# Attention stream on eight cores: the output projection two units earlier, its sums ahead of a maximum, evictions behind the exponential

## Chip, cores and metric

One Trainium2 chip, all eight NeuronCores. Every core runs the same program on one batch row (2048 tokens of width 1024); no data passes between cores. The time is that of the slowest core, in microseconds (us) on the device.

## What is computed

```
x  = layernorm(x)                            # per core: 2048 x 1024
s  = relu-attention block(x)                 # 16 heads, then out projection, layernorm
g  = silu(ffn(x))
x  = x + s * g

ffn: two layers of
  h   = shift_token(x)                       # second half of the columns, one token later
  q, k, v = split(h @ wqkv)                  # 8 heads of 64
  q, k = l2norm, scales, rotary_xpos         # cosines, sines
  o   = local_attention(q, k, v)             # each query: the 512 keys before it, and its own; softmax
  x   = x + o @ wo                           # output projection
  h   = layernorm(shift_token(x)) * lg + lb
  x   = x + (a * gelu(g)) @ w2,   a, g = split(h @ w1)
```

The change touches the local attention of the two layers, up to `h`.

## The kernel before

The program goes through the relu-attention, then twice (layers `l` = 0 and 1) through a *stream* of attention and a feed-forward phase. Each engine has its own queue, written out by hand and run strictly in order; semaphores (`wait_ge`, `then_inc`) are all that ties them together.

The stream goes over 16 tiles of 128 tokens. Step `a` (from -3 to 15) attends for tile `a` in eight *units*, one head each (`h` = 0 to 7, `u` = 8a + h); a full tile has five key tiles, 640 columns (tiles 0 to 3 fewer). Between the units, tiles ahead are prepared and tiles behind are finished. In a unit

- TensorE (PE, `t_tensor`) computes the scores of unit `u + 2`, with the masks (L1009, L1013), turns the attention weights of `u` (`weight_turn`, L1047) into PSUM bank 1, weighs the values with those of `u - 1` (`weigh`, L1059), and then does the side work of two slots, `hA` and `hB` (`side`): `v(a+2)` in unit 0; the two halves of `qk(a+2)` in units 1 and 2 to 3; in units 2, 4, 6 and 7 the turns of the normalised output (`o_turn`), of query and key (`qk_turn`), of the tile's input (`z_turn`) and of the layer norm's output (`h_turn`, tile a - 3); in units 6B and 7B the halves of `out_project(a-1)`.
- VectorE (DVE, `t_vector`) takes the maximum of the scores of `u + 2` (`top`, L1115), copies the turned weights (`evict`, L1110), and then does the unit's side work: `o_norm`, `l_stats`, `l_norm`, `squares`, `sines` (L1160), `residual` (L1166), which adds half of the output projection to the tile in `z`.
- ScalarE (ACT, `t_scalar`) moves the unit's side products out of PSUM (`v_evict`, `move_out`, `o_evict`, `qk_evict`, `z_evict`, `h_evict`) and then computes the exponential of unit `u + 2` (`weights`, L1228) with its row sums.
- GpSimd (POOL, `t_gpsimd`) does in each step, in this order: a cast of tile a + 3, scale and shift of the layer norm of tile a - 3 (L1339, L1344, after DVE's `l_norm`), the norm of query and key of tile a + 2 (`qk_norm`, L1351), and after DVE's sines the cosines and the sum (`rotate`, L1359, L1363). At step 14 it also issues the loads of the first feed-forward weights.
- SyncE (SP, `t_sync`) copies, after both sums of a tile, its rows one token on (L1440, L1441), for `l_stats` two steps later.

Banks: both halves of the output projection, and both halves of `qk`, use PSUM bank 0, one after the other. `v` and the four turns all use bank 2, so each waits for the eviction of the one before: `o_turn` for `v_evict`, `qk_turn` for `o_evict`, `z_turn` for `qk_evict`, `h_turn` for `z_evict`, and `v` of the next step for `h_evict` (`ht_ev`). Scores alternate between two pairs of banks.

Order inside a unit before the change: on DVE maximum, copy, side work, with `residual(a-1, 0)` at the end of unit 7 and `residual(a-1, 1)` in unit 0 of the next step (for tile 14 behind the stream, in `m_vector`); on ACT side work, then the exponential. The second half of the projection overwrites the first in bank 0, so it waits for the first sum:

```
elif t < NT - 1:
    e.wait_ge(s["d_set"], 2 * (T0 + t) + 1)
```

Of the kernel before, what the change touches and what calls it, by code (L numbers as in the profile page):

```python
# [13 lines left out]
NT = 16  # L14
# [829 lines left out]
def is_tile(t):  # L844
    return 0 <= t < NT
# [28 lines left out]
def t_tensor(e, k, l):  # L874
# [79 lines left out]
    def out_project(t, part):  # L954
        if part == 0:
            if t == 0:
                e.wait_ge(s["wo_in"], 16 * (l + 1))
            e.wait_ge(s["ot_ev"], T0 + t + 1)
            if t + 3 < NT:
                e.wait_ge(s["qc_set"], 2 * (T0 + t + 4))  # L960
            else:
                e.wait_ge(s["d_set"], 2 * (T0 + t))
        elif t < NT - 1:

            e.wait_ge(s["d_set"], 2 * (T0 + t) + 1)
        for g in range(4):
            ins = e.matmul(bank(k, out_bank(t, part)), oT[:, g, :], wo[:, g, part * 512:(part + 1) * 512],  # L967
                           start=(g == 0), stop=(g == 3))
        ins.then_inc(s["wo_mm"], 1)
# [17 lines left out]
    def side(a, slot):  # L987
        if is_tile(a + 2):
            if slot in ("0A", "0B"):
                v(a + 2, int(slot == "0B"))  # L990
            elif slot in ("1A", "1B"):
                qk(a + 2, 0, int(slot == "1B"))
            elif slot in ("2B", "3A"):
                qk(a + 2, 1, int(slot == "3A"))
        if slot == "2A" and is_tile(a - 1):
            o_turn(a - 1)
        elif slot == "4A" and is_tile(a + 1):
            qk_turn(a + 1)
        elif slot == "6A" and is_tile(a + 3):
            z_turn(a + 3)  # L1000
        elif slot in ("6B", "7B") and is_tile(a - 1):
            out_project(a - 1, int(slot == "7B"))
        elif slot == "7A" and is_tile(a - 3):
            h_turn(a - 3)

# [88 lines left out]
def t_vector(e, k, l, own, y_stats, y_finish):  # L1094
    s, b = k.sem, k.at[l]
    T0, U0 = NT * l, 128 * l
    atT, nm, sums = three(b["atT"], 2), b["nm"], three(b["sums"], 2)
    rs, on = b["rs"], b["on"]
    zt, sh, aw = three(b["z"], NT), three(b["sh"], 2), b["aw"]
    lbn = b["lbn"].rearrange("p (b c d) -> p b c d", b=2, c=2)  # L1100
    lmv = three(b["lmv"], 2)
    qk, sq, ss = b["qk"], b["sq"], three(b["ss"], 2)
    ts = b["ts"].rearrange("p (t j o r d) -> p t j o r d", t=NT, j=2, o=1, r=2)

    def evict(u):
        w = span(u // 8) * 128
        e.wait_ge(s["t_mm"], U0 + u + 1)
        if u >= 2:
            e.wait_ge(s["av_mm2"], U0 + u - 1)
        e.tensor_copy(atT[:, u % 2, 0:w], turned(k)[:, 0:w]).then_inc(s["e_set"], 1)  # L1110

    def top(u):
        w = span(u // 8) * 128
        e.wait_ge(s["s_mm"], U0 + u + 1)
        e.tensor_reduce(nm[:, u % 4:u % 4 + 1], bank(k, score_bank(u), 2)[:, 0:w], axis=AX.X, op=ALU.max,  # L1115
                        negate=True).then_inc(s["m_set"], 1)

    def o_norm(t):
        e.wait_ge(s["av_mm2"], U0 + 8 * (t + 1))
        if t >= 1:  # L1120
            e.wait_ge(s["on_set"], T0 + t)
        own.mark(e.reciprocal(rs, sums[:, t % 2, :]))
        own.settle()
        if t >= 1:
            e.wait_ge(s["ot_mm"], T0 + t)
        e.tensor_tensor(on.rearrange("p (h d) -> p h d", h=8), bank(k, 7).rearrange("p (h d) -> p h d", h=8),
                        rs.rearrange("p (h o) -> p h o", o=1).broadcast_to([128, 8, HD]),
                        ALU.mult).then_inc(s["on_set"], 1)

    def l_stats(t):  # L1130
        e.wait_ge(s[f"sh_in{t % 2}"], sh_count(l, t))
        if t >= 2:
            e.wait_ge(s["l_norm"], 2 * (T0 + t - 1))
        own.mark(e.bn_stats(lbn[:, t % 2, 0, :], zt[:, t, 0:512]))
        own.mark(e.bn_stats(lbn[:, t % 2, 1, :], sh[:, t % 2, :]))
        own.settle()
        e.bn_aggr(lmv[:, t % 2, 0:2], lbn[:, t % 2, :, :].rearrange("p c d -> p (c d)")).then_inc(s["l_var"], 1)

    def l_norm(t):
        e.wait_ge(s["l_rstd"], T0 + t + 1)  # L1140
        if t >= 1:
            e.wait_ge(s["l_set"], T0 + t)
        mu, r = lmv[:, t % 2, 0:1], lmv[:, t % 2, 2:3]
        e.tensor_scalar(aw, zt[:, t, 0:512], mu, r, ALU.subtract, ALU.mult).then_inc(s["l_norm"], 1)
        e.tensor_scalar(sh[:, t % 2, :], sh[:, t % 2, :], mu, r, ALU.subtract, ALU.mult).then_inc(s["l_norm"], 1)

    def squares(t):
        e.wait_ge(s["sq_set"], 2 * (T0 + t + 1))
        own.mark(e.reduce_sum(ss[:, 0, :], sq.rearrange("p (h d) -> p h d", h=16), axis=AX.X))
        own.settle()  # L1150
        e.tensor_scalar(ss[:, 0, :], ss[:, 0, :], 1e-24, None, ALU.max).then_inc(s["ss_set"], 1)

    def sines(t):
        e.wait_ge(s["tab_set"], 2 * (t + 1) if l == 0 else 2 * NT + 2)
        e.wait_ge(s["qk_set"], T0 + t + 1)
        q5 = qk.rearrange("p (j h r d) -> p j h r d", j=2, h=8, r=2)
        s5 = sq.rearrange("p (j h r d) -> p j h r d", j=2, h=8, r=2)
        for j in range(2):
            for r in range(2):
                e.tensor_tensor(s5[:, j, :, r, :], q5[:, j, :, 1 - r, :],  # L1160
                                ts[:, t, j, :, r, :].broadcast_to([128, 8, 32]), ALU.mult).then_inc(s["t2_set"], 1)

    def residual(t, part):
        e.wait_ge(s["wo_mm"], 2 * (T0 + t) + part + 1)
        half = zt[:, t, part * 512:(part + 1) * 512]
        e.tensor_tensor(half, half, bank(k, out_bank(t, part)), ALU.add).then_inc(s["d_set"], 1)  # L1166

    stream_free(e, k, l)
    for a in STEPS:
        if a == 0:  # L1170
            top(0)
            top(1)
        for h in range(8):
            u = 8 * a + h
            if is_tile(a):
                if u + 2 < 128:
                    top(u + 2)
                evict(u)
            if h == 0:
                if is_tile(a - 2):  # L1180
                    residual(a - 2, 1)
                if is_tile(a - 1):
                    o_norm(a - 1)
            elif h == 1 and is_tile(a - 3):
                l_stats(a - 3)
            elif h == 2 and l == 0 and a == -1:
                y_finish(13)
            elif h == 3 and is_tile(a - 3):
                l_norm(a - 3)
            elif h == 4 and is_tile(a + 2):  # L1190
                squares(a + 2)
            elif h == 7:
                if is_tile(a + 2):
                    sines(a + 2)
                if is_tile(a - 1):
                    residual(a - 1, 0)
                if l == 0 and -2 <= a <= 0:

                    if a == -2:
                        y_stats(14)  # L1200
                        y_stats(15)
                    y_finish((12, 14, 15)[a + 2])
    return residual, o_norm, l_stats, l_norm


# [5 lines left out]
def t_scalar(e, k, l, own, y_rstd):  # L1211
# [71 lines left out]
    for a in STEPS:  # L1283
        if a == 0:
            weights(0)
            weights(1)
        for h in range(8):
            u = 8 * a + h
            if h == 1 and is_tile(a + 2):
                v_evict(a + 2)  # L1290
                if l == 0 and a < 0:
                    y_rstd(16 + 2 * a)
                    y_rstd(17 + 2 * a)
            elif h == 2:
                if is_tile(a + 2):
                    move_out(a + 2, 0)
                if is_tile(a - 1):
                    o_evict(a - 1)
                if is_tile(a - 3):
                    l_rstd(a - 3)  # L1300
            elif h == 3 and is_tile(a + 2):
                move_out(a + 2, 1)
            elif h == 4 and is_tile(a + 1):
                qk_evict(a + 1)
            elif h == 5 and is_tile(a + 2):
                r_norm(a + 2)
            elif h == 6 and is_tile(a + 3):
                z_evict(a + 3)
            elif h == 7 and is_tile(a - 3):
                h_evict(a - 3)  # L1310
            if is_tile(a) and u + 2 < 128:
                weights(u + 2)
    return o_evict, l_rstd, h_evict


# [389 lines left out]
def m_vector(e, k, l, residual, o_norm, l_stats, l_norm):  # L1705
# [10 lines left out]
        e.wait_ge(s["o_mul"], i + 1)  # L1716
        e.tensor_tensor(sf[:, i % 4, :], sf[:, i % 4, :], xf[:, i % 4, :], ALU.add).then_inc(s["o_fin"], 1)

    residual(NT - 2, 1)
    o_norm(NT - 1)  # L1720
    l_stats(NT - 3)
    l_norm(NT - 3)
# [111 lines left out]
```

## Time and profile before

| | us |
|---|---|
| median of three runs | 2441.38 |
| the three runs | 2437.11, 2560.78, 2441.38 |
| the profiled execution | 2432.89 |
| its span on the slowest core | 2431.1 |
| spans of the eight cores | 2422.6 to 2431.1 |

| engine | busy us | share of the span |
|---|---|---|
| PE | 2101.7 | 86% |
| DVE | 1153.8 | 47% |
| ACT | 982.7 | 40% |
| POOL | 826.1 | 34% |

All views are of one profiled execution, on its slowest core, in microseconds from the start of the span; a duration of one instruction may be given in ns. An engine's busy share is an average over phases with different limits: in the feed-forward phases PE is nearly always busy, in the stream no engine is. A timeline row gives start, duration, engine, line and operation, output from input, shapes and count (consecutive equal instructions are merged), and in brackets how long the engine had been idle and what ended that. The granted clock is TensorE's, as a share of 2.4 GHz.

### The profile page before, as it was taken

How to read it: one execution, taken by the hardware profiler on the slowest of the kernel's cores; microseconds unless marked ns; L12 is line 12 of the kernel's file. 1: busy time of each engine (PE TensorE's matmuls, PEld its weight loads, DVE VectorE, ACT ScalarE, POOL GpSimd, SP SyncE). 2: the span in 40 equal slices, each digit the busy share in tenths (PEclk: the TensorE clock that was granted, in tenths of full speed). 3: DMA queues.
4: the chain of work that ended last, by engine and by line, in shares of the span. 5: the costliest groups of instructions: out<-in, count | busy, mean ns of one | idle time of the engine just before them, and what ended most of it. 6: DMA issues, size and time to landing. Idle time of an engine off the chain costs nothing.

```text
span 2431.1 us, 38355 instructions; the slowest of 8 cores (2422.6 to 2431.1 us)
## 1 busy us (share of the span) xinstructions
PE 2101.7 (86%) x12493; PEld 1013.7 (42%) x12720; DVE 1153.8 (47%) x1690; ACT 982.7 (40%) x1721; POOL 826.1 (34%) x633
## 2 busy tenths in 40 slices
PE   4999999999985777778999999957777789999998
PEld 2443223333233455554444444434555544444443
DVE  3414777777755667664221111136776742211235
ACT  3414776666644556553210111045665622101121
POOL 1000134554456555552520310134555425203111
PEclk9999999999996989889999999979998989999999
DMA  9504300001133200013860345300000137703458
GB/s 222 159 1 114 52 18 27 29 33 36 35 110 98 81 11 14 11 37 63 134 112 1 55 76 103 64 2 12 12 15 10 38 64 125 118 1 56 75 142 303
DMA packets 53404, 162.34 MB, mean 67 GB/s; under 512 B 6016, under 2 KB 6784, under 8 KB 52704
## 3 DMA queue, kind: packets, MB, share of 16 engines
q0 software_dynamic: 30560, 90.19, 21.0%
q1 hardware_dynamic: 20352, 61.29, 7.7%
q10 hardware_dynamic: 2304, 8.39, 0.9%
q8 instruction: 113, 1.85, 0.3%
q14 instruction: 75, 0.61, 0.1%
HBM read 199.70 MB, written 25.17 MB: 92 GB/s over the span
## 4 chain that ended last, share of the span: by engine, by line
PE 73%; DVE 9%; issue 6%; DMA 6%; ACT 5%; POOL 1%; DVEq 0%; ACTq 0%; SPq 0%; POOLq 0%
PE psum L1619 24%; PE psum L1639 10%; PE psum L572 9%; PE psum L902 6%; PE psum L559 5%; PE psum L464 5%; PE psum L967 3%; PE psum L361 2%; PE psum L579 2%; PE psum L1009 2%; DMA sh<-z 2%; DVE sq L1160 2%; DVE wst L629 2%; DMA sf<-scr_s 2%; PE psum L1047 2%
## 5 line engine op out<-in xcount | busy, mean ns | idle before, releaser
L1619 PE MATMUL psum<-h2T,w1b 128*128 128x512 bf16 x2696 | 593.3, 379 | 6.7 <-DVE z L1759 3.1
L1619 PEld LDWEIGHTS psum<-h2T,w1b 128*128 128x128 bf16 x2752 | 268.6, 98 | 327.0 <-issue 5.6
L1691 ACT ACTIVATE gel<-psum,b1g 128x512 f32<-128x512 f32 (+1 forms) x176 | 111.4, 684 | 608.7 <-PE psum L1619 608.7
L629 DVE TENSOR_SCALAR wst<-psum 128x1024 bf16<-128x1024 f32 x256 | 310.9, 1223 | 97.4 <-PE psum L559 97.3
L692 ACT ACTIVATE wst<-psum 128x1024 bf16<-128x1024 f32 x256 | 258.3, 1021 | 144.2 <-PE psum L559 144.2
L1115 DVE TENSOR_REDUCE nm<-psum 128x1 f32<-128x640 f32 (+4 forms) x256 | 188.6, 737 | 218.7 <-PE psum L1013 167.2
L572 PE MATMUL psum<-wst,va 128*128 128x512 bf16 x986 | 263.9, 382 | 17.0 <-DVE us L636 9.1
L1746 DVE SCALAR_TENSOR_TENSOR h4a<-psum,b1a,gel 128x512 bf16<-128x512 f32 x136 | 95.8, 746 | 361.8 <-ACT gel L1691 361.8
L1228 ACT ACTIVATE attn<-psum,nm 128x640 bf16<-128x640 f32 (+4 forms) x256 | 186.3, 728 | 155.6 <-DVE nm L1115 153.7
L1639 PE MATMUL psum<-w2b,h4a 128*128 128x512 bf16 x1064 | 238.7, 379 | 1.5 <-issue 0.3
L902 PE MATMUL psum<-wf,zT 128*128 128x512 bf16 x717 | 196.2, 409 | 40.4 <-ACT qk L1242 24.6
L1495 POOL DMA_DIRECT2D w1b<-w_f x88 | 48.7, 554 | 534.7 <-PE psum L1619 529.9
L1009 PE MATMUL psum<-kz,qr 128*128 128x128 bf16 (+1 forms) x752 | 130.6, 266 | 90.5 <-ACT attn L1228 90.2
L559 PE MATMUL psum<-qTa,kTa 64*128 64x512 bf16 x1024 | 175.7, 383 | 25.7 <-DVE wst L629 17.1
L771 POOL TENSOR_TENSOR qTa<-us,den 64x512 bf16<-64x512 f32 x64 | 80.9, 1264 | 275.6 <-ACT den L708 270.8
L1639 PEld LDWEIGHTS psum<-w2b,h4a 128*128 128x128 bf16 x1088 | 104.1, 98 | 133.7 <-issue 11.9
L967 PE MATMUL psum<-wo,oT 128*128 128x512 bf16 x226 | 81.1, 491 | 74.9 <-DVE z L1166 69.4
L572 PEld LDWEIGHTS psum<-wst,va 128*128 128x128 bf16 x1024 | 77.5, 97 | 152.4 <-issue 99.2
L1759 DVE TENSOR_TENSOR z<-z,psum 128x1024 f32<-128x1024 f32 x32 | 39.0, 1220 | 204.7 <-PE psum L1639 204.7
L1047 PE MATMUL psum<-ident,attn 128*128 128x128 bf16 x1120 | 116.8, 236 | 12.9 <-DVE atT L1110 12.8
L1009 PEld LDWEIGHTS psum<-kz,qr 128*128 128x128 bf16 x752 | 70.4, 107 | 123.9 <-issue 107.0
L559 PEld LDWEIGHTS psum<-qTa,kTa 64*128 64x128 bf16 x1024 | 49.8, 93 | 171.5 <-issue 165.7
(120 smaller groups left out, 2858.7 us busy)
## 6 DMA issues: line engine op xcount, KB each, us to landing
w1b<-w_f POOLq DMA_DIRECT2D x84, 512.0 KB, 5.8
w2b<-w_f POOLq DMA_DIRECT2D x22, 512.0 KB, 9.6
xr<-x SPq DMA_DIRECT2D x16, 512.0 KB, 6.5
scr_xn<-xr ACTq DMA_DIRECT2D x16, 512.0 KB, 5.1
yx<-scr_xn SPq DMA_DIRECT2D x16, 512.0 KB, 3.9
scr_s<-yx SPq DMA_DIRECT2D x16, 512.0 KB, 2.6
z<-scr_xn SPq DMA_DIRECT2D x16, 512.0 KB, 6.9
xf<-x POOLq DMA_DIRECT2D x16, 512.0 KB, 6.7
```

The costliest lines, as they stand in the source:

```text
L559: e.matmul(bank(k, 2 * (r % 3) + j), kT[rows, hp, tile_rows(t)], qT[rows, hp, c * 512:(c + 1) * 512], start=True, stop=True, tile_position ...
L572: ins = e.matmul(bank(k, 6 + j), va[:, t, g % 8, 64 * j:64 * j + 128], ws[:, i % 4, j * 512:(j + 1) * 512], start=(t == 0), stop=(t == 15))
L629: e.tensor_scalar(ws[:, i % 4, :], bank(k, 2 * (ring_item(i) % 3), 2), 0.0, None, ALU.max).then_inc(s["ev_dve"], 1)
L692: e.activation(ws[:, i % 4, :], bank(k, 2 * (ring_item(i) % 3), 2), AF.Relu).then_inc(s["ev_act"], 1)
L902: ins = e.matmul(out, zT[:, t % 2, kk, lo:lo + 128], wf[:, kk, j * 512:(j + 1) * 512], start=(kk == 0), stop=(kk == KT - 1))
L967: ins = e.matmul(bank(k, out_bank(t, part)), oT[:, g, :], wo[:, g, part * 512:(part + 1) * 512], start=(g == 0), stop=(g == 3))
L1009: return e.matmul(bank(k, score_bank(u), 2)[:, j * 128:(j + m) * 128], qr[:, a % 2, h // 2, :], kz[:, h % 2, h // 2, slot:slot + m, :], st ...
L1047: ins = e.transpose(turned(k)[:, tile_rows(j)], attn[:, u % 3, tile_rows(j)], ident)
L1115: e.tensor_reduce(nm[:, u % 4:u % 4 + 1], bank(k, score_bank(u), 2)[:, 0:w], axis=AX.X, op=ALU.max, negate=True).then_inc(s["m_set"], 1)
L1228: e.activation(attn[:, u % 3, 0:w], bank(k, score_bank(u), 2)[:, 0:w], AF.Exp, bias=nm[:, u % 4:u % 4 + 1], accum_out=sums[:, a % 2, h:h + ...
L1619: ins = e.matmul(pair[:, nch * 512:(nch + 1) * 512], w[:, kk, ag * 128:(ag + 1) * 128], h2T[:, kk, half * 1024 + nch * 512:half * 1024 + ( ...
L1639: ins = e.matmul(bank(k, pair + nch), h4_tile(b, kt)[0:rows, tile_rows(ti)], w2[0:rows, kt, nch * 512:(nch + 1) * 512], start=(kt == 0), s ...
```

## The change

`out_project(a-1)` goes from the slots 6B and 7B to 5A and 6B. DVE adds its halves ahead of the maximum of units 6 and 7 of the same step; for tile 14 this replaces the sum behind the stream. The sines go from unit 7 to unit 6, behind the copy. On ACT, products of the same unit (`o_evict` with `l_rstd`, `qk_evict`, `z_evict`, `h_evict`) are moved out behind the unit's exponential; the second `move_out` goes from unit 3 to unit 4 and stays, like the rest, ahead of it.

```diff
@@ side (PE) @@
-        elif slot in ("6B", "7B") and is_tile(a - 1):
-            out_project(a - 1, int(slot == "7B"))
+        elif slot in ("5A", "6B") and is_tile(a - 1):
+            out_project(a - 1, int(slot == "6B"))
@@ t_vector (DVE) @@
             u = 8 * a + h
+            if h in (6, 7) and is_tile(a - 1):
+                residual(a - 1, h - 6)
             if is_tile(a):
                 if u + 2 < 128:
                     top(u + 2)
                 evict(u)
             if h == 0:
-                if is_tile(a - 2):
-                    residual(a - 2, 1)
                 if is_tile(a - 1):
                     o_norm(a - 1)
...
-            elif h == 7:
-                if is_tile(a + 2):
-                    sines(a + 2)
-                if is_tile(a - 1):
-                    residual(a - 1, 0)
-                if l == 0 and -2 <= a <= 0:
...
+            elif h == 6 and is_tile(a + 2):
+                sines(a + 2)
+            elif h == 7 and l == 0 and -2 <= a <= 0:
...
@@ t_scalar (ACT) @@
-            elif h == 2:
-                if is_tile(a + 2):
-                    move_out(a + 2, 0)
+            elif h == 2 and is_tile(a + 2):
+                move_out(a + 2, 0)
+            elif h == 4 and is_tile(a + 2):
+                move_out(a + 2, 1)
+            elif h == 5 and is_tile(a + 2):
+                r_norm(a + 2)
+            if is_tile(a) and u + 2 < 128:
+                weights(u + 2)
+
+            if h == 2:
                 if is_tile(a - 1):
                     o_evict(a - 1)
                 if is_tile(a - 3):
                     l_rstd(a - 3)
-            elif h == 3 and is_tile(a + 2):
-                move_out(a + 2, 1)
             elif h == 4 and is_tile(a + 1):
                 qk_evict(a + 1)
-            elif h == 5 and is_tile(a + 2):
-                r_norm(a + 2)
             elif h == 6 and is_tile(a + 3):
                 z_evict(a + 3)
             elif h == 7 and is_tile(a - 3):
                 h_evict(a - 3)
-            if is_tile(a) and u + 2 < 128:
-                weights(u + 2)
@@ m_vector @@
-    residual(NT - 2, 1)
     o_norm(NT - 1)
```

## Rows read from the trace of the kernel before

**Rows 1.** Stretches: length, busy (instructions) of PE, PEld, DVE, ACT, POOL, PEclk, DMA.

```profile
842.00:866.00 24.00, 18.21 (x172) 12.32 (x175) 16.06 (x32) 14.14 (x32) 14.16 (x13) 0.86 0.03 12
866.00:890.00 24.00, 17.84 (x187) 12.38 (x188) 17.44 (x34) 14.45 (x33) 13.10 (x11) 0.93 0.04 13
```

**Rows 2.** Waits of 842 to 1077: waiting line, releaser, total, times, longest.

```profile
PE psum L1009 <- ACT attn L1228: 25.9, 20, 1.6
PE psum L967 <- DVE z L1166: 25.4, 10, 2.5
```

**Rows 3.** Timeline of PE: first scores matmul of units, and one `o_turn`.

```profile
831.29 0.22 PE L1009 MATMUL psum<-kz,qr 128*128 128x128 bf16 x1 [1.69 <-ACT attn L1228]
833.32 0.22 PE L1009 MATMUL psum<-kz,qr 128*128 128x128 bf16 x1
...
976.39 0.22 PE L1009 MATMUL psum<-kz,qr 128*128 128x128 bf16 x1
...
981.21 0.22 PE L1009 MATMUL psum<-kz,qr 128*128 128x128 bf16 x1
...
983.75 0.22 PE L1009 MATMUL psum<-kz,qr 128*128 128x128 bf16 x1
...
986.87 0.22 PE L1009 MATMUL psum<-kz,qr 128*128 128x128 bf16 x1
...
987.68 0.39 PE L941 MATMUL psum<-ident,on 128*128 128x128 bf16 x4
...
989.28 0.22 PE L1009 MATMUL psum<-kz,qr 128*128 128x128 bf16 x1
...
995.94 0.22 PE L1009 MATMUL psum<-kz,qr 128*128 128x128 bf16 x1 [1.60 <-ACT attn L1228]
```

**Rows 4.** Timeline of DVE: normalised output of steps 4 and 13, both layers.

```profile
840.83 0.69 DVE L1126 TENSOR_TENSOR on<-psum,rs 128x512 bf16<-128x512 f32 x1 [0.17 <-DVE rs L1122]
...
1056.26 0.69 DVE L1126 TENSOR_TENSOR on<-psum,rs 128x512 bf16<-128x512 f32 x1 [0.17 <-DVE rs L1122]
...
1694.39 0.69 DVE L1126 TENSOR_TENSOR on<-psum,rs 128x512 bf16<-128x512 f32 x1 [0.17 <-DVE rs L1122]
...
1905.56 0.69 DVE L1126 TENSOR_TENSOR on<-psum,rs 128x512 bf16<-128x512 f32 x1 [0.17 <-DVE rs L1122]
```

**Rows 5.** Timeline of DVE: sines of step 1, then operations of step 10.

```profile
792.50 1.42 DVE L1160 TENSOR_TENSOR sq<-qk,ts 128x256 f32<-128x256 f32 x4
...
981.87 0.82 DVE L1115 TENSOR_REDUCE nm<-psum 128x1 f32<-128x640 f32 x1 [1.66 <-PE psum L1013]
...
983.01 0.68 DVE L1166 TENSOR_TENSOR z<-z,psum 128x512 f32<-128x512 f32 x1
...
991.07 0.54 DVE L1144 TENSOR_SCALAR aw<-z,lmv 128x512 f32<-128x512 f32 x1
...
993.11 1.21 DVE L1149 TENSOR_REDUCE ss<-sq 128x16 f32<-128x1024 f32 x1
...
1001.51 1.42 DVE L1160 TENSOR_TENSOR sq<-qk,ts 128x256 f32<-128x256 f32 x4
```

**Rows 6.** Timeline of POOL: product of step 1, then scale and product, step 10.

```profile
788.24 1.90 POOL L1351 TENSOR_TENSOR qk<-qk,ss 128x1024 f32<-128x1024 f32 x1 [1.40 <-ACT ss L1260]
...
992.21 1.26 POOL L1339 TENSOR_TENSOR aw<-aw,lg 128x512 f32<-128x512 f32 x1 [5.58 <-DVE sh L1145]
...
997.10 1.90 POOL L1351 TENSOR_TENSOR qk<-qk,ss 128x1024 f32<-128x1024 f32 x1
```

**Rows 7.** Timeline of ACT: an exponential and `h_evict` of step 10.

```profile
982.84 0.79 ACT L1228 ACTIVATE attn<-psum,nm 128x640 bf16<-128x640 f32 x1 [3.13 <-DVE nm L1115]
...
1001.23 1.02 ACT L1233 ACTIVATE h2T<-psum 128x1024 bf16<-128x1024 bf16 x1 [1.25 <-PE psum L984]
```

**Rows 8.** End of stream: chain row of layer 0; timeline row, layer 1.

```profile
1080.70 21.95 DMA sh<-z
...
1951.17 0.69 DVE L1134 BATCH_NORM_STATS2 lbn<-z 128x6 f32<-128x512 f32 x1 [2.35 <-DMA sh<-z]
```

More of the change, by code:

```diff
@@ L1191, in t_vector @@
                 squares(a + 2)
-            elif h == 7:
-                if is_tile(a + 2):
-                    sines(a + 2)
-                if is_tile(a - 1):
-                    residual(a - 1, 0)
-                if l == 0 and -2 <= a <= 0:
[L1199 to L1202, printed above, removed]
+            elif h == 6 and is_tile(a + 2):
+                sines(a + 2)
+            elif h == 7 and l == 0 and -2 <= a <= 0:
+                if a == -2:
+                    y_stats(14)
+                    y_stats(15)
+                y_finish((12, 14, 15)[a + 2])
     return residual, o_norm, l_stats, l_norm
```

## The prediction

> **What bounds the kernel now.** I read the page first. Its chain of work that ended last runs through the big matmul phases and, twice (once for each layer), through the stream, which the change alone touches. There no engine is full, so I asked for busy time by stretches: in 24 us of the stream PE is busy 18, DVE 16 to 17, ACT and POOL 13 to 14 [rows 1]. What sets the pace is a ring of waits. The granted clock in the same rows is 0.86 and 0.93, not 1: 28% and 14% of the time TensorE stands on the lower of its two levels, 1.2 instead of 2.4 GHz.
>
> Next, the waits of ten full steps [rows 2]. In every step PE waits 2.5 us for DVE's sum (L1166) before the second half of the output projection, and twice, in units 5 and 6, about 1.3 us for an exponential (25.9 us in 20 waits). The change aims at both.
>
> Then one step in order of time. PE's scores matmuls open its units [rows 3]: 2.54, 3.12, 2.41, and so on to 995.94, which is 14.73 us for units 0 to 5, all on the upper level. Unit 6 of that step ran on the lower level; in an earlier one on the upper level it took 2.03 (831.29 to 833.32); with one more key tile I take 2.1. Unit 7, 976.39 to 981.21, took 4.82. The step at the upper level is 14.73 + 2.1 + 4.82 = 21.65 us. The measured step is longer: nine steps of layer 0 take 215.43 us, 23.94 each, and nine of layer 1 211.17, 23.46 each [rows 4]. So the lower level costs 2.29 us in a step of layer 0. At a mean clock of 0.895 it comes one and a half times a step (a step of the 0.93 kind has one such stretch, one of the 0.86 kind two): 1.5 us a stretch.
>
> **The change, part by part.**
>
> Output projection. Eight matmuls a step go from units 6 and 7 to units 5 and 6; none is added. Part 0 lands in the gap behind unit 5. Its price is nothing: PE waits there anyway for the exponential [rows 2]. Part 1 no longer waits in unit 7, because its sum is done ahead of unit 6's maximum. The 2.5 us of PE waiting go.
>
> Sums. Two of 0.68 us (983.01 in [rows 5]) go ahead of the maxima of units 6 and 7; unit 0 loses one, so the normalised output of unit 0 is ready 0.68 us earlier and unit 1 loses its wait for it. The shift copies on SP, two DMAs a step, follow the second sum and start about a unit earlier; nothing in the full steps waits for them.
>
> Sines. They go from unit 7 to the end of unit 6 on DVE, and this adds a wait: they need POOL's product of qk (L1351). POOL begins 1.14 us after DVE starts the layer norm (991.07 [rows 5], 992.21 [rows 6]) and ends the product at 999.00, 6.79 later. Before, the sines began 2.5 us after that, at 1001.51 [rows 5]. Now DVE reaches them sooner than POOL: from the layer norm it has two halves of 0.54, three maxima with copies at 1.14 each (981.87 to 983.01), the squares' 1.21 and a sum of 0.68, 6.4 us in all [rows 5], against 8.1 (below). So it waits over 1 us. Behind the waiting sines queue the second sum, the maximum and the copy of unit 7, and for these wait the exponential and PE's next transposition.
>
> ACT. Exponentials no longer queue behind evictions of the same unit: the one of unit 4 comes ahead of the three copies of `qk_evict`, for which PE's longest wait in [rows 2] is 1.6 us. But the evictions now wait for the exponential, and all turns share one bank. So the last one, `h_evict` of unit 7, comes behind an exponential that waits for the maximum that waits for the sines; and the value projection `v` of the next step waits for `h_evict` (through `ht_ev`). Before, this eviction was done (1001.23 + 1.02 [rows 7]) long before `v` wanted the bank. I take this as the new end of the ring.
>
> The new ring, from one layer norm start to the next:
> - layer norm to POOL 1.14, POOL's five products 6.79, handoff to DVE 0.15 (the maximum 981.87 + 0.82 [rows 5] to the exponential 982.84 [rows 7]): 8.08
> - sines 1.42, second sum 0.68: 2.10
> - start of the maximum to start of the exponential 0.97, the exponential 0.79: 1.76
> - `h_evict` 1.02 and handoff 0.15: 1.17
> - `v`: unit 0 is 2.54 and its side work starts 0.81 in (986.87 to 987.68 [rows 3]): 1.73
> - unit 1 without its wait, 0.81 + 1.73: 2.54
> - unit 2 as before: 2.41
> - unit 3 to the layer norm (989.28 [rows 3] to 991.07 [rows 5]): 1.79
>
> Sum 21.47 us, against 21.65. At equal clock the change gives back nearly all that it takes away.
>
> So the clock decides. From `h_turn` to `v` PE then has, in some 4 us, one group of scores, one transposition and one weighing: it is mostly idle once a step, where before it was so in units 5 and 6 and again in unit 7. One stretch on the lower level remains, 1.5 us, of which a little falls where PE waits anyway: I take 1.4. Bounds: nothing, if the clock stays up, and 2.9, two stretches, if the thinner units 5 and 6 still count as idle. The step becomes 22.87 us.
>
> The page "TensorE: Matmul & The Clock Gate" of the Trainium skill (section "HAM oscillation — how this bites in real kernels") has it that the array is throttled again by long gaps between bursts, as when each tile waits for a DMA. By that rule the gap here would leave the clock up and the step at 21.47. The rows speak against it: the clock already falls in steps whose longest wait is 2.5 us [rows 1, 2].
>
> **The sum.** Ten full steps (the tenth taken like the nine): layer 0 gains 10 x (23.94 - 22.87) = 10.7, layer 1 10 x (23.46 - 22.87) = 5.9. Steps 1 and 2 have no layer norm on POOL: there the product was ready at 790.14 [rows 6] and the sines began at 792.50 [rows 5], so they can come 2.2 earlier; I take 2 each, 4 a layer, and nothing for steps 0 and 3 (bounds: a loss of 1, the wait of the sines in step 0, and a gain of 2 each). The last two steps have no `v`, and their evictions hold nothing: of the two waits of [rows 2], 2.5 and 1.3 to 2.6, I take half, 2 a step, 4 a layer. At the end of the stream the shift copy queues behind the first feed-forward weights and lands 21.95 us later, and in layer 1 DVE waits 2.35 for it [rows 8]; issued a unit earlier, ahead of POOL's load, it lands before: 2 more. The sum moved into the last step from behind it costs nothing, DVE waits there. Together 10.7 + 5.9 + 8 + 8 + 2 = 34.6, say 35.
>
> The profiled execution took 2432.89 us, its span and 1.8 around it: 2432.9 - 35 = 2398. It lies 8.5 below the median of the runs shown, 2441.38; on that scale the forecast is 2406 us, 1.4% less.
>
> **Rivals.**
>
> A, the forecast, 2406, its own range 2390 to 2422 (0.4 us a step either way on 20 steps, the edges as they are). Chance 0.50.
>
> B, the clock stays up: the steps at 21.47 give 24.7 + 19.9, with the edges 18: 62.6, so 2379. For it: what remains idle is one stretch of two. Against: that stretch is as empty as those before. Beside it stands the page's rule above. Chance 0.25.
>
> C, two stretches a step: 21.47 + 2.9 = 24.4; the steps lose 4.6 and 9.4, the edges give 18: 2437. For it: in units 5 and 6 PE still waits for DVE, which there does squares and a sum ahead of the maximum. Against: the projection fills part of it. Chance 0.17.
>
> D, slower: the lower level holds on through `v`, units 1, 2 and the start of 3, all in the ring, 6.7 us of matmuls that would take twice as long: 28.2 a step, 2441 + 42 + 47 - 18 = 2512. It is slower than before once the lower level costs over 3.1 us a step, and by 2% from 5.6. Against it: in the rows of before all of units 1 to 3 run on the upper level. Chance 0.08.
>
> **Chances.** A change of 2%, 49 us, is about what a measurement of this kernel tells from none. Faster by more: nearly all of B and a little of A, 0.27. Slower by more: most of D, 0.06. Within 2%: 0.67. The range reaches from below B to C, 2368 to 2440, and leaves out D and B's far side.
>
> **What would show it.** In the profile after: no wait of L967 for z; units 5 and 6 without their 1.3 us waits for an exponential; DVE idle ahead of the sines, released by POOL; PE idle ahead of `v`, released by `h_evict`; steps of 22 to 23.5 us; the clock in full steps at 0.92 to 0.94. If the idle ahead of the sines is missing, POOL was not in the ring; if `v` waits for something other than `h_evict`, my last link is wrong; if the steps are 21.5 at a clock near 1, B holds.

## The result and the profile after

The changed kernel takes 2413.68 us, median of 4 runs (2411.85 to 2416.74). Its ratio to the kernel before is 0.9896, 95% interval 0.9873 to 0.992: 1.0% faster, where 1.4% was forecast (2406), and inside the range of 2368 to 2440. The sum behind the forecast is another matter: the full steps, which were to give about half of the gain, became longer. Some executions of a kernel are disturbed and take some per cent longer, so the times of kernels behind this sentence are medians of the undisturbed ones (2439.2 for the kernel before), and for the change to ACT's order alone, which has only two of those, both stand.

The profiled execution took 2414.17 us; its slowest core is core 2, span 2412.5. The page of before showed core 6. To compare like with like, the next two fences are both of core 2 (stretches as in [rows 1]: length, busy and instructions of PE, PEld, DVE, ACT, POOL, PEclk, DMA). They run from the first normalised output of layer 0 (L1126) to the fourth, from there to the thirteenth (nine full steps), and on to the last. First the kernel before:

```profile
776.47:840.18 63.71, 44.76 (x391) 27.82 (x390) 37.87 (x83) 36.25 (x92) 37.10 (x29) 0.91 0.28 92
840.18:1051.30 211.12, 160.14 (x1641) 109.66 (x1639) 149.25 (x279) 128.49 (x288) 121.03 (x100) 0.91 0.04 13
1051.30:1111.56 60.26, 42.90 (x450) 31.63 (x448) 41.63 (x77) 30.31 (x67) 23.96 (x20) 0.83 0.24 50
```

The same view of the kernel after:

```profile
777.93:833.51 55.58, 40.19 (x379) 25.12 (x379) 37.17 (x83) 36.01 (x91) 34.91 (x28) 0.95 0.35 106
833.51:1048.65 215.14, 169.53 (x1640) 110.60 (x1641) 149.33 (x279) 129.48 (x289) 121.09 (x100) 0.86 0.04 12
1048.65:1104.79 56.14, 42.60 (x456) 29.90 (x456) 41.95 (x77) 30.47 (x69) 24.80 (x20) 0.86 0.24 53
```

The middle row grew from 211.12 to 215.14 us although PE does the same work (some 1640 matmul records); they take 169.53 us in place of 160.14, and the granted clock of the stretch fell from 0.91 to 0.86. The first row lost 8.1 us, the last 4.1. The same marks on all eight cores, as means (us):

| stretch | before | after | gain | forecast |
|---|---|---|---|---|
| ahead of the full steps, layer 0 + 1 | 65.1 + 67.6 | 55.0 + 56.6 | 21.2 | 8 |
| nine full steps, layer 0 + 1 | 211.6 + 210.1 | 213.8 + 214.1 | -6.3 | 14.9 |
| last three steps, layer 0 + 1 | 58.7 + 59.9 | 55.8 + 55.6 | 7.1 | 10 |

With 0.9 lost ahead of and between these stretches, core by core the last normalised output comes 21.2 us earlier in the profiled executions. So all of the gain, and more, comes from the edges of the two streams, where 18 of 35 were forecast. (The forecast's 16.6 for ten full steps is 14.9 for nine.)

The waits of the stretch 834 to 1070 of after, core 2 (waiting line, releaser, total, times, longest), answer to [rows 2]:

```profile
PE psum L1047 <- DVE atT L1110: 24.6, 19, 2.1
DVE sq L1160 <- POOL qk L1350: 15.3, 10, 1.5
PE psum L1009 <- ACT kz L1270: 8.6, 10, 0.9
PE psum L902 <- ACT h2T L1230: 6.0, 10, 0.7
```

The two waits at which the change aims are gone: none of L967 for DVE's `z`, 25.4 us before, and none of the scores (L1009) for an exponential, 25.9 before. Three of the four rows are their successors, and two of these were forecast: DVE waits 1.5 us a step for POOL's product ahead of the sines, and PE waits for `h_evict` (L1230) ahead of `v` (L902). Between them PE's transposition (L1047) waits 2.1 us for a copy that stands on DVE behind the late sines. The fourth row is new as well and was not forecast: scores wait 0.9 us a step for `qk_evict` (L1270), which now comes behind its unit's exponential; this lies beside the ring, whose way from the layer norm to the sines goes over POOL.

One turn of the ring, core 2. DVE, from the layer norm to the maximum of unit 7:

```profile
987.87 0.54 DVE L1144 TENSOR_SCALAR aw<-z,lmv 128x512 f32<-128x512 f32 x1
...
995.93 1.43 DVE L1160 TENSOR_TENSOR sq<-qk,ts 128x256 f32<-128x256 f32 x4 [1.53 <-POOL qk L1350]
997.28 0.68 DVE L1166 TENSOR_TENSOR z<-z,psum 128x512 f32<-128x512 f32 x1
997.87 0.82 DVE L1115 TENSOR_REDUCE nm<-psum 128x1 f32<-128x640 f32 x1
```

ACT, the exponential of unit 7 and the eviction behind it:

```profile
998.84 0.79 ACT L1225 ACTIVATE attn<-psum,nm 128x640 bf16<-128x640 f32 x1 [2.84 <-DVE nm L1115]
...
999.63 1.01 ACT L1230 ACTIVATE h2T<-psum 128x1024 bf16<-128x1024 bf16 x1
```

PE, `v` of one step, the first scores of units 1, 2 and 3, and the end of the step (a trailing bracket is the idle time ahead and its releaser):

```profile
975.34 0.69 PE L1047 MATMUL psum<-ident,attn 128*128 128x128 bf16 x5 [2.09 <-DVE atT L1110]
...
976.89 3.57 PE L902 MATMUL psum<-wf,zT 128*128 128x512 bf16 x8 [0.59 <-ACT h2T L1230]
980.25 0.31 PE L1009 MATMUL psum<-kz,qr 128*128 128x128 bf16 x1
...
981.82 2.02 PE L902 MATMUL psum<-wf,zT 128*128 128x512 bf16 x8
983.67 0.22 PE L1009 MATMUL psum<-kz,qr 128*128 128x128 bf16 x1
...
986.08 0.22 PE L1009 MATMUL psum<-kz,qr 128*128 128x128 bf16 x1
...
999.24 0.69 PE L1047 MATMUL psum<-ident,attn 128*128 128x128 bf16 x5 [2.09 <-DVE atT L1110]
999.72 0.47 PE L1059 MATMUL psum<-vr,atT 128*128 128x64 bf16 x5
1000.78 0.59 PE L902 MATMUL psum<-wf,zT 128*128 128x512 bf16 x1 [0.59 <-ACT h2T L1230]
```

The reader is to compare like operations: eight 512-column matmuls take 3.57 us at 976.89 and 2.02 at 981.82; scores take 0.31 at 980.25 and 0.22 at 983.67; the transposition takes 0.69 at 975.34, and 0.44 on the upper level (925.61 below). So from the idle time of 2.09 us until some 982 us TensorE stands on its lower level, 1.2 GHz, through `v` and most of unit 1.

Put term by term beside the forecast's ring:

| term | forecast, upper level | after |
|---|---|---|
| layer norm to sines (987.87 to 995.93) | 8.08 | 8.06 |
| sines and second sum (to 997.87) | 2.10 | 1.94 |
| maximum to end of exponential (to 999.63) | 1.76 | 1.76 |
| `h_evict` and handoff (to 1000.78) | 1.17 | 1.15 |
| `v` to unit 1 (976.89 to 980.25) | 1.73 | 3.36 |
| unit 1 (to 983.67) | 2.54 | 3.42 |
| unit 2 (to 986.08) | 2.41 | 2.41 |
| unit 3 to the layer norm (to 987.87) | 1.79 | 1.79 |
| sum | 21.58 | 23.89 |

The measured step, from one L1126 to the next on core 2, is 23.89 (976.98 to 1000.87). The eight forecast terms add to 21.58, not to the 21.47 that the prediction wrote down; the slip is 0.11 a step. With after's own 8.06, 1.94 and 1.15 in place, the ring at the upper level is 21.38. What is left, 2.51 us, is the two terms of `v` and unit 1.

One full step of the changed kernel, on core 0 in layer 0, stayed on the upper level throughout. The same step on core 0 and on core 1 (stretches as above):

```profile
926.99:948.71 21.72, 15.45 (x182) 11.19 (x187) 16.47 (x31) 14.73 (x34) 13.80 (x12) 1.00 0.04 14
928.64:952.88 24.24, 19.18 (x187) 12.56 (x187) 16.58 (x32) 14.74 (x34) 13.79 (x12) 0.85 0.04 12
```

and PE of core 0 at its start:

```profile
925.61 0.44 PE L1047 MATMUL psum<-ident,attn 128*128 128x128 bf16 x5 [2.09 <-DVE atT L1110]
925.88 0.31 PE L1059 MATMUL psum<-vr,atT 128*128 128x64 bf16 x5
927.37 1.67 PE L902 MATMUL psum<-wf,zT 128*128 128x512 bf16 x7 [1.18 <-ACT h2T L1230]
```

The order of work is the same, and so is the work of DVE, ACT and POOL; only the clock differs, and with it 2.52 us of the step. (This step is some 0.35 longer than its neighbours at the lower level too, 24.24 beside 23.89.) So the price of the lower level can be read in the changed kernel itself, and no other link of the ring is needed for it.

### The profile page after: what moved, and what is told of

It reads as the page before. It is cut to its first block, busy times and chain, and to the rows that moved or that the text cites. A ratio compares the mean times of both kernels' runs of the same rounds, so it can differ in the third digit from the quotient of the medians.

```text
span 2412.5 us, 38582 instructions; the slowest of 8 cores (2399.2 to 2412.5 us)
## 1 busy us (share of the span) xinstructions
PE 2124.3 (88%) x12720; PEld 1002.7 (42%) x12720; DVE 1153.4 (48%) x1690; ACT 984.7 (41%) x1721; POOL 824.6 (34%) x633
## 4 chain that ended last, share of the span: by engine, by line
PE 66%; issue 9%; DVE 9%; DMA 6%; ACT 5%; POOL 3%; DVEq 0%; ACTq 0%; POOLq 0%; SPq 0%
PE psum L1618 24%; PE psum L1638 10%; PE psum L572 9%; PE psum L902 7%; PE psum L559 5%; PE psum L464 5%; POOL qk L1350 2%; PE psum L579 2%; DVE nm L1115 2%; DMA sh<-z 2%; DVE wst L629 2%; PE psum L361 2%; DMA sf<-scr_s 2%; DMA w<-wv_a 1%; DVE sq L1160 1%
## 5 line engine op out<-in xcount | busy, mean ns | idle before, releaser
L902 PE MATMUL psum<-wf,zT 128*128 128x512 bf16 x768 | 238.5, 460 | 49.0 <-ACT qk L1239 24.9
L572 PE MATMUL psum<-wst,va 128*128 128x512 bf16 x1024 | 269.7, 382 | 12.1 <-DVE us L636 8.5
L559 PE MATMUL psum<-qTa,kTa 64*128 64x512 bf16 x1024 | 176.2, 383 | 25.4 <-DVE wst L629 17.1
L1047 PE MATMUL psum<-ident,attn 128*128 128x128 bf16 x1120 | 117.7, 238 | 86.2 <-DVE atT L1110 85.8
L1009 PE MATMUL psum<-kz,qr 128*128 128x128 bf16 (+1 forms) x752 | 126.8, 260 | 41.8 <-ACT kz L1270 29.0
L902 PEld LDWEIGHTS psum<-wf,zT 128*128 128x128 bf16 x768 | 78.2, 113 | 151.9 <-issue 113.9
L1338 POOL TENSOR_TENSOR aw<-aw,lg 128x512 f32<-128x512 f32 x32 | 40.5, 1266 | 253.7 <-DVE sh L1145 253.7
L1047 PEld LDWEIGHTS psum<-ident,attn 128*128 128x128 bf16 x1120 | 82.0, 106 | 101.0 <-issue 98.7
```

What stands on the lines that cost most here:

```text
L559: e.matmul(bank(k, 2 * (r % 3) + j), kT[rows, hp, tile_rows(t)], qT[rows, hp, c * 512:(c + 1) * 512], start=True, stop=True, tile_position ...
L572: ins = e.matmul(bank(k, 6 + j), va[:, t, g % 8, 64 * j:64 * j + 128], ws[:, i % 4, j * 512:(j + 1) * 512], start=(t == 0), stop=(t == 15))
L902: ins = e.matmul(out, zT[:, t % 2, kk, lo:lo + 128], wf[:, kk, j * 512:(j + 1) * 512], start=(kk == 0), stop=(kk == KT - 1))
L1009: return e.matmul(bank(k, score_bank(u), 2)[:, j * 128:(j + m) * 128], qr[:, a % 2, h // 2, :], kz[:, h % 2, h // 2, slot:slot + m, :], st ...
L1047: ins = e.transpose(turned(k)[:, tile_rows(j)], attn[:, u % 3, tile_rows(j)], ident)
```

## The experiments

The theory after the result: the ring is as forecast, and all of the miss in the full steps is the clock, which falls because PE has almost nothing to do between `h_turn` and `v`. The rivals: the ring has a link that the prediction missed, and the clock is only a bystander; or one part of the change, the sines or ACT's order, costs more than the rest gains. Each edit below is against the changed kernel unless it says otherwise. The ratio is to the kernel before as it ran beside that kernel (2439.2 us beside the changed kernel, 2435.5 beside e1, e2, e4 and e6, 2434.3 beside e3, e5 and e7). Steps are means over the eight cores and nine full steps, layer 0 and layer 1; the clock is of 860 to 1020 us on core 2 (0.91 before, 0.86 after).

| kernel | us | ratio to before (95%) | step, layers 0, 1 | clock |
|---|---|---|---|---|
| before | 2439.2 | | 23.51, 23.34 | 0.91 |
| after | 2413.7 | 0.9896 (0.9873 to 0.992) | 23.76, 23.79 | 0.86 |
| e4: more matmuls for PE | 2377.9 | 0.9758 (0.9739 to 0.9777) | 21.70, 21.69 | 0.96 |
| e1: `h_evict` first | 2356.3 | 0.9677 (0.966 to 0.9694) | 20.86, 20.95 | 0.97 |
| e6: ACT undone | 2351.5 | 0.9654 (0.9639 to 0.9669) | 20.53, 20.44 | 0.99 |
| e7: ACT and sines undone | 2321.5 | 0.9537 (0.9515 to 0.9558) | 19.59, 19.64 | 1.00 |
| e2: sines undone | 2317.7 | 0.9554 (0.9476 to 0.9631) | 19.30, 19.34 | 1.00 |
| e3: sines undone, `h_evict` first | 2315.1 | 0.951 (0.9491 to 0.9528) | 19.30, 19.34 | 1.00 |
| e5: ACT's order alone on before | 2418 to 2420 | | 22.59, 22.82 | 0.96 |

**More work for PE (e4).** In unit 0 of steps 2 to 13, behind the scores and a wait for the second sum of the step before, PE does four more 512-column matmuls into PSUM bank 0, which is free then; nothing that they compute is used.

```diff
+    def fill(a):
+        e.wait_ge(s["d_set"], 2 * (T0 + a - 1))
+        for g in range(4):
+            e.matmul(bank(k, 0), oT[:, g, :], wo[:, g, 0:512], start=(g == 0), stop=(g == 3))
...
+                if h == 0 and 2 <= a <= 13:
+                    fill(a)
                 weight_turn(u)
```

> The changed kernel with work added that nobody uses: in unit 0 of steps 2 to 13, between the scores and the transposition, PE waits for the second sum and does four 512-column matmuls into the free bank 0. Theory clock by idle: PE's idle ahead of v is what lowers the clock for v and unit 1; with 0.9 us of matmuls in it the clock of full steps rises from 0.86 to 0.93 or more and the step falls from 23.9 to 21.5 to 22.7 us although PE does more; the whole 20 to 45 us shorter. Rival (the lower level comes for another reason, or from the whole step's load): the clock stays at 0.86 to 0.87 and the step is the same or up to 0.9 us longer, the whole 0 to 18 us longer.

More work made the kernel some 35 us faster. The steps come in two lengths; the stretches of two neighbours on core 2 of this kernel are

```profile
965.90:988.91 23.01, 18.09 (x181) 11.45 (x184) 16.48 (x32) 14.37 (x34) 13.46 (x12) 0.93 0.04 13
988.91:1010.27 21.36, 16.46 (x181) 11.16 (x184) 16.47 (x32) 14.37 (x34) 13.44 (x12) 1.00 0.04 13
```

and, on its PE timeline, the added matmuls (L990) with the start of `v` behind them, in a step at the upper level and in the first of those two:

```profile
942.23 0.81 PE L990 MATMUL psum<-wo,oT 128*128 128x512 bf16 x3 [1.17 <-DVE z L1173]
...
944.70 1.89 PE L902 MATMUL psum<-wf,zT 128*128 128x512 bf16 x8 [0.96 <-ACT h2T L1237]
...
963.59 0.81 PE L990 MATMUL psum<-wo,oT 128*128 128x512 bf16 x3 [1.16 <-DVE z L1173]
...
966.06 3.52 PE L902 MATMUL psum<-wf,zT 128*128 128x512 bf16 x8 [0.96 <-ACT h2T L1237]
969.42 0.22 PE L1014 MATMUL psum<-kz,qr 128*128 128x128 bf16 x1
```

(Of four added matmuls the trace has three records.) At a clock of 1.00 the step is 21.36, against the 21.38 of the ring: no link is missing. With the lower level in `v` alone, and unit 1 already at 0.22 a scores matmul, it is 23.01: one `v` at the lower level costs 1.65. In the changed kernel the lower level goes on into unit 1 and costs 2.51. DVE, ACT and POOL are busy alike in both rows; only PE's clock differs. This settles the clock as the cause of the miss in the full steps. Work in the empty place raises it, from 0.86 to 0.96; that it matters where in the step PE waits, and not only how much it does in the whole step, is shown by e5 below.

**`h_evict` first (e1).** The last eviction of unit 7 goes back ahead of the exponential.

```diff
                 r_norm(a + 2)
+            elif h == 7 and is_tile(a - 3):
+                h_evict(a - 3)
             if is_tile(a) and u + 2 < 128:
                 weights(u + 2)
...
-            elif h == 7 and is_tile(a - 3):
-                h_evict(a - 3)
```

> The changed kernel with one edit: in unit 7 ACT moves h_evict out ahead of the exponential again. Theory ring (layer norm, POOL, sines, maximum, exponential, h_evict, v): h_evict runs while ACT waits for the maximum (idle 2.8 us there), v no longer waits for it, the ring is 1.1 us shorter, some 20.3 us on the upper clock level; a step goes from 23.9 to 21.9 to 22.9 us, the whole by 20 to 40 us to about 2380. Rival (the step is held by something ahead of v, such as the copy of unit 7, and the last link adds nothing): steps 23.5 to 24, the whole within 8 us of the changed kernel.

The expected 21.9 to 22.9 a step was too long, and the gain of 20 to 40 us too small: it is some 55. 20.24 is the step at the upper level. PE of this kernel, core 2, at the start of such a step and, two steps on, at the start of one at the lower level:

```profile
893.97 0.44 PE L1047 MATMUL psum<-ident,attn 128*128 128x128 bf16 x5 [2.09 <-DVE atT L1110]
894.25 0.31 PE L1059 MATMUL psum<-vr,atT 128*128 128x64 bf16 x5
894.61 1.67 PE L902 MATMUL psum<-wf,zT 128*128 128x512 bf16 x7
896.12 0.22 PE L1009 MATMUL psum<-kz,qr 128*128 128x128 bf16 x1
...
934.46 0.69 PE L1047 MATMUL psum<-ident,attn 128*128 128x128 bf16 x5 [2.09 <-DVE atT L1110]
```

`v` now follows the weighing at once. The ring leaves DVE by the copy to PE's transposition, 1.37 us behind the start of the maximum (997.87 to 999.24 in the changed kernel), and from there PE takes 2.15 to unit 1 (893.97 to 896.12): 8.06 + 1.94 + 1.37 + 2.15 + 2.54 + 2.41 + 1.79 = 20.26, against 20.24 measured. The wait of 2.09 us is still there in every step, and in most steps the clock does not fall. So with that one gap the clock falls in some 50 of the 144 full steps of the eight cores, and with the wait ahead of `v` behind it, as in the changed kernel, in 141. The two together do not always lower it: the step of core 0 above had both waits, 2.09 and 1.18 us, and kept the upper level.

**ACT undone (e6).** ACT has its order of before, the rest stays changed.

```diff
-            if is_tile(a) and u + 2 < 128:
-                weights(u + 2)
-
             if h == 2:
+                if is_tile(a + 2):
+                    move_out(a + 2, 0)
...
                 h_evict(a - 3)
+            if is_tile(a) and u + 2 < 128:
+                weights(u + 2)
```

> The changed kernel with ACT's order of before (evictions ahead of the exponential in every unit, second move_out in unit 3); projection, sums and sines as changed. Theory ring: the exponentials of units 3 and 4 come 1.3 to 1.8 us later, but they end outside the ring; h_evict is off the end of the ring as in e1, about 20.2 us at the upper level; steps 21.7 to 22.9, the whole 20 to 40 us shorter than the changed kernel. Rival (the exponentials' earlier place is what the change gains): PE's waits of 1.3 us in units 5 and 6 come back and the whole is 10 to 40 us longer than the changed kernel.

20.5 a step and some 60 us less in all, both beyond what was expected, again because the clock nearly stays up (0.99). PE's waits for an exponential do come back (0.9 us, twice a step), as the rival had it, but they lie beside the ring and the time does not follow them. It agrees with e1: at the upper level the step is 20.25 here and 20.24 there, so of ACT's new order the one place that lengthens the ring is `h_evict`.

**Sines undone (e2).** DVE's sines go back to the end of unit 7, behind the maximum and the copy.

```diff
-            elif h == 6 and is_tile(a + 2):
-                sines(a + 2)
-            elif h == 7 and l == 0 and -2 <= a <= 0:
+            elif h == 7:
+                if is_tile(a + 2):
+                    sines(a + 2)
...
```

> The changed kernel with one edit: DVE does the sines at the end of unit 7, behind the second sum, the maximum and the copy, instead of at the end of unit 6. Theory ring: the wait for POOL no longer stands ahead of unit 7's maximum, so exponential, h_evict and v come about 2.4 us earlier, at the upper level a step of about 19 us; PE's idle ahead of v shrinks under 1 us and with it the time on the lower level. Steps 19 to 20.5 us, the whole 70 to 100 us shorter than the changed kernel, about 2325. Rival (POOL is not in the ring, its wait only fills idle time of DVE; the clock or ACT set the step): steps 23 to 24, the whole within 15 us of the changed kernel.

The timeline of DVE in this kernel, core 2, around the end of a step:

```profile
982.25 0.82 DVE L1115 TENSOR_REDUCE nm<-psum 128x1 f32<-128x640 f32 x1
982.99 0.48 DVE L1110 COPY atT<-psum 128x640 bf16<-128x640 bf16 x1
983.39 1.42 DVE L1160 TENSOR_TENSOR sq<-qk,ts 128x256 f32<-128x256 f32 x4
```

The timeline of its PE in the same stretch:

```profile
983.79 0.44 PE L1047 MATMUL psum<-ident,attn 128*128 128x128 bf16 x5
984.07 0.31 PE L1059 MATMUL psum<-vr,atT 128*128 128x64 bf16 x5
985.38 1.67 PE L902 MATMUL psum<-wf,zT 128*128 128x512 bf16 x7 [1.00 <-ACT h2T L1230]
```

The sines wait for nothing, the maximum of unit 7 no longer stands behind them, and PE's longest idle time at this place is 1.00, not 2.09. `h_evict` is still behind the exponential here; it costs little when the exponential is early (e3 below). The clock is 1.00 and every step 19.30.

**ACT and sines undone (e7).** Only the projection and its sums are moved: the kernel before with part 0 in unit 5, part 1 in unit 6 and the sums ahead of the maxima of units 6 and 7.

```diff
-        elif slot in ("6B", "7B") and is_tile(a - 1):
-            out_project(a - 1, int(slot == "7B"))
+        elif slot in ("5A", "6B") and is_tile(a - 1):
+            out_project(a - 1, int(slot == "6B"))
...
+            if h in (6, 7) and is_tile(a - 1):
+                residual(a - 1, h - 6)
...
```

> The kernel before with the move of projection and sums alone: ACT's order and the sines' place as before. Theory ring: nothing waits for POOL ahead of unit 7's maximum and h_evict is early; the step is then set by POOL's sum of query and key (tok), which the first move_out of the next step waits for, 18.7 to 19.5 us; the whole 2305 to 2325, within 10 us of the kernel that puts the sines back alone. Rival (ACT's new order carries gain once POOL is out of the ring): 20 us or more longer than that kernel, steps of 20.5 us and more.

This part alone is worth 4.6%. Its stretch ahead of the full steps takes 54.5 and 57.0 us, as short as after's 55.0 and 56.6, with the sines where they were before: the gain there belongs to the moved projection and sums, not to the sines. Its steps of 19.6 lie just above the 18.7 to 19.5 expected, and the whole is within 10 us of e2, as the theory had it.

**ACT's order alone (e5).** The kernel before with nothing but ACT's new order.

```diff
+            if is_tile(a) and u + 2 < 128:
+                weights(u + 2)
+
             if h == 2:
...
                 h_evict(a - 3)
-            if is_tile(a) and u + 2 < 128:
-                weights(u + 2)
```

> The kernel before with ACT's new order alone (evictions behind the exponential, second move_out in unit 4); projection, sums and sines as before. Theory ring: in that kernel the exponentials are not what sets the step, the sum ahead of the projection's second half is; at the upper level 21.4 against 21.65 us, so steps 23 to 24 and the whole 0 to 15 us shorter than the kernel before. Rival (the order on ACT is the gain of the change): 20 to 40 us shorter.

2417.8 and 2419.5, beside 2432.4 to 2435.3 for the kernel before on the same chip: some 15 us shorter, at the far end of what was expected; its steps of 22.6 and 22.8 lie below the 23 to 24. Its stretch ahead of the full steps keeps 64.1 and 63.6. One of its steps on core 2:

```profile
884.57:905.94 21.37, 16.08 (x185) 11.09 (x183) 16.57 (x31) 14.47 (x32) 13.45 (x12) 1.00 0.04 14
```

At a clock of 1.00 this kernel's step is as long as the changed kernel's ring (21.37 and 21.38), with the same work in it, and yet its clock is 0.96 on core 2, and 0.93 over the full steps of all cores, not 0.86. The kernels differ in where in the step PE waits. So PE's load over the whole step does not explain the lower clock of the changed kernel; what belongs to each of its waits is shown only as far as e1 and e4 go.

**Sines undone and `h_evict` first (e3).** Both edits of e1 and e2 together.

```diff
+                if is_tile(a + 2):
+                    sines(a + 2)
...
+            elif h == 7 and is_tile(a - 3):
+                h_evict(a - 3)
             if is_tile(a) and u + 2 < 128:
                 weights(u + 2)
```

> The changed kernel with both edits, sines in unit 7 and h_evict ahead of the exponential of unit 7. Theory ring: if the step of the kernel with the sines back (19.3 us) is set by h_evict ahead of v (0.8 us of waiting there), it falls to 18.9 or less, the whole by 5 to 10 us; if it is set by tok ahead of move_out (0.7 us of waiting), it stays at 19.3 within 0.1, the whole within 4 us. No theory gives more than 10 us either way.

The shortest median of all, 4.9% under before (0.9491 to 0.9528) and by the ratios 3.9% of the kernel before under the changed kernel; from e2 it can't be told apart by these intervals. Its step is 19.30, the same as in e2, so `h_evict` no longer sets it. What does is only argued: in the waits of 850 to 1020 on core 2 of this kernel ACT stands in every step ahead of the first `move_out` (L1238) for POOL's `tok`,

```profile
ACT sq L1238 <- POOL tok L1362: 9.2, 9, 1.0
```

and no run took that wait away.

**What the four kernels with the moved projection say together.** Sines in unit 7: 2321.5 with ACT's old order, 2317.7 with the new. Sines in unit 6: 2351.5 with the old, 2413.7 with the new. The sines alone cost some 30 us, ACT's order alone makes no difference that the intervals tell from none (4 us), and both together cost some 90. Each puts a link into the same chain, maximum behind sines and eviction behind exponential, and only with both is the lower level there in nearly every full step (0.86).

## Why the prediction was right in part and wrong in part

**The ring: right.** The waits named ahead of the result are there in the trace after, and at the upper level the step is 21.36 (e4), and 21.38 by after's own terms, where 21.47 was written (21.58 by its terms). The step of the sum that follows, that this gives back nearly all that the change takes away, held.

**The price of the lower level: wrong, and this is the term that failed.** The prediction took one stretch at 1.5 us and said that a little of it "falls where PE waits anyway", 1.4 in all. One stretch in `v` alone costs 1.65 (e4), since all of `v` is on the ring and nothing hides it; and in the changed kernel it does not end with `v` but lasts from the transposition at 975.34 into unit 1, 2.51. That is inside the bounds of 0 to 2.9, and near the price of rival C (2.9, two stretches), and by the clock, 0.86, the step spends as much time on the lower level as the prediction's steps with two stretches; but the mechanism is neither A's nor C's. Units 5 and 6, where C had it, run on the upper level: it is one long stretch, the beginning of rival D, and it ends in unit 1 and not in unit 3. The clock of a full step is 0.86, not the 0.92 to 0.94 that was to show A right. The 1.5 came from sharing 2.29 us among one and a half stretches in [rows 4], a mean over stretches that lie in units 6 and 7 of the kernel before; the rows had none in `v` to measure, and the lower level's price is set by the work that it falls on. On core 6 of the kernel before, the second half of the projection and the scores behind it are slow, `v` is not:

```profile
1003.67 1.87 PE L967 MATMUL psum<-wo,oT 128*128 128x512 bf16 x4 [2.54 <-DVE z L1166]
...
1005.33 0.31 PE L1009 MATMUL psum<-kz,qr 128*128 128x128 bf16 x1
...
1006.82 1.89 PE L902 MATMUL psum<-wf,zT 128*128 128x512 bf16 x7
```

For the kernel before the price was right: its steps take 21.66 us at a clock of 1.00, some 23.2 at 0.93 and 24.5 at 0.86 (core 2). It was carried over to a place where it does not hold.

**The full steps: 21 us too many.** Forecast 14.9 for eighteen steps, measured -6.3. The step of 23.78 in place of 22.87 takes 16.4 of the 21.2. The rest is the base: layer 0 of core 6 in [rows 4], 23.94 a step, was the slowest of the eight cores. The other seven took 211.0 to 211.3 for nine steps where core 6 took 215.43. Against the mean of 23.51 the forecast began 3.8 too high in layer 0, and 1.1 in layer 1 (23.46 against 23.34).

**The edges: too low in sum, wrong in cause.** Forecast 18, measured 27 (21.2 + 7.1 - 0.9). The last steps gave 7.1 for 10. Ahead of the full steps 8 was taken, for the earlier sines; 21.2 came, and e7 shows that it came from the projection and the sums. There too PE's waits for the sum ended (2.77 us of L967 at 793.90 in the trace of before, core 2), and the clock rose from 0.91 to 0.95, but how much belongs to which was not taken apart. The shift copy at the end of the stream did not land before DVE wanted it: DVE still waits for it, 0.73 us in layer 0 (1091.19) and 0.68 in layer 1 (1930.83, 2.35 before).

**The total: near, by luck.** 2413.7 lies 8 us from the forecast of 2406, but in the stretches above 22 us came where 33 were forecast: 21 too little in the full steps and 10 too much at the edges, which in part hid it. The own range of A, 2390 to 2422, is also wider than its reason: 0.4 us a step on 20 steps is 8 us either way, not 16.

**The rivals.** B, the clock stays up, fell for the changed kernel; what it priced, a step of 21.47, is what e4 shows at 1.00. The rule named beside it, in the Trainium skill's page "TensorE: Matmul & The Clock Gate", section "HAM oscillation — how this bites in real kernels", that long gaps between bursts throttle the array, does not describe this trace: the longest gap ahead of the fall is 2.09 us. The same page of the Trainium skill, section "A second HAM failure mode: psum-queue depth-cycling", has another pattern, in which short idles between groups of matmuls, often repeated, make the clock go up and down. The trace is nearer to that, though here it is two idles once a step: with 2.09 and 0.59 us, and 0.95 us of short matmuls between them, the clock falls, and with work in the first it falls less often (e4). D was the direction in which the miss lay, but the point from which it decides, 3.1 us a step, was not reached.

**What was not asked.** The prediction priced the sines and ACT's order as they stood in the diff, with an added wait each, and saw that the two waits are in series. It did not work out the ring with one of them left as it was. The same rows would have given it: without the sines ahead of the maximum the 8.08 and the 1.42 of the sines leave the chain to `v`.

## What to carry to other kernels

Where two edits each put a wait into the same chain, price the chain with either one left out: here the move of the projection alone is worth 4.6%, and two reorderings beside it gave back all but 1.0%. Where idle time lowers an engine's clock, as here, a gap on the ring costs its own length and then the slow work behind it, so ask which work stands right behind the gap and whether anything hides it. And take the base of a sum from several cores: in layer 0 one core's steps were 2% longer than those of the other seven.

## What the runs showed of the hardware that was not expected

With idle times of 2.09 and 0.59 us in a step of 24 TensorE was at 1.2 GHz for some 7 us of it (0.86 mean granted clock), while the same 2.09 us without the 0.59 left it at 2.4 GHz in most steps (e1, 0.97). Four matmuls a step whose results nobody reads, 0.9 us of work, made the kernel some 35 us faster (2413.7 to 2377.9). With the same order of work the step then took either 21.36 or 23.01 us, often in turn, with the same waits of 1.2 and 0.96 us ahead of `v`, and one step of the changed kernel kept the upper level (1.00, core 0) where the same step of core 1 lost it (0.85): what PE did just ahead does not by itself say whether the clock falls. What else decides stays open.
